# TensorE's order in the first attention stage: weighing the values ahead of the other slots' moves

### What is the reference?

```python
def stieltjes_attention(Q, K, V, scale, causal, q, num_iter):   # q = 1, num_iter = 4
    s = jnp.einsum('bhnd,bhmd->bhnm', Q, K) * scale
    lam = s_masked.max(-1) + 1.0
    for _ in range(num_iter):
        d = jnp.maximum(lam[..., None] - s, EPS)
        w = jnp.where(mask, d ** (-q), 0.0)
        f = w.sum(-1) - 1.0
        fp = -q * jnp.where(mask, d ** (-q - 1.0), 0.0).sum(-1)
        lam = lam - f / fp
    p = jnp.where(mask, d ** (-q), 0.0)      # d of the last lam
    p = p / p.sum(-1, keepdims=True)
    return jnp.einsum('bhnm,bhmd->bhnd', p, V)
...
x = _layernorm(x + _L0_attn_ref(x, L0_attn_Wqkv, L0_attn_Wo), axis=-1)   # 16 heads of 8, n = 256
x = _layernorm(x + _L0_ffn_ref(...), axis=-1)
x = _layernorm(x + _L1_attn_ref(...), axis=-1)
x = _layernorm(x + _L1_ffn_ref(...), axis=-1)
```

### Which lines change?

In the loop over the slots, `weigh_values` now stands directly behind `score` of its slot. Before, it stood behind the moves and turns of all three slots. For slot 2 the place is the same as before; for slots 0 and 1 it is now ahead of what the later slots do in that step. In the tail, where no scores are made, it stays where it was. The other engines' orders are as before.

```diff
@@ -511,6 +511,9 @@
                             if not (isinstance(use, int) and use == 0):
                                 pe.wait_ge(wT_ready[s], use * 2)
                             score(pair, s, u, chunk)
+                            for ended in finished(i, step, first, tail, 0):
+                                if ended[0] == s:
+                                    weigh_values(ended[2], s, *ended[1:2], *ended[3:])
                         elif phase == 1:
                             pe.wait_ge(lam_ready[s], use + 1)
                             move(s, chunk, c["ident"], lam[s], dist_ready[s])
@@ -522,7 +525,8 @@
                         else:
                             turn_weights(s, use)
                     for s, use, pair, at, u, chunk in finished(i, step, first, tail, 0):
-                        weigh_values(pair, s, use, at, u, chunk)
+                        if tail:
+                            weigh_values(pair, s, use, at, u, chunk)
                     for job, n, u, start in jobs(i, step, first, last, tail):
                         if job == TURN_X:
                             turn_x(n, u, i + 1 + (1 - u), False)
```

### What did one profiled run look like?

One profiled execution on the slowest core, in us unless ns is written; L12 is line 12 of the kernel. 1 busy time (PEld: TensorE's weight loads), 2 busy tenths in 40 slices (PEclk: granted clock), 3 DMA queues, 4 the chain that ended last, 5 costly groups with the idle time before them and its releaser, 6 DMA issues. The chain is left out here.

```text
span 5564.9 us, 94109 instructions
## 1 busy us (share of the span) xinstructions
PE 4532.7 (81%) x32180; PEld 3220.3 (58%) x32180; DVE 3229.0 (58%) x10586; ACT 3025.2 (54%) x6487; POOL 361.5 (6%) x491
## 2 busy tenths in 40 slices
PE   6877777777777878728199999999799999997998
PEld 4555555555555555627066666666455555566775
DVE  5777777777777777500355555555444444444444
ACT  5777777777777677303055555555355555553222
POOL 0000000000000000041511111111100000000000
PEclk9889999999999898669599999999899999997999
DMA  0000000000000001012100000000000000000001
GB/s 14 10 8 9 9 9 9 9 9 9 9 9 9 9 9 45 1 57 77 44 1 0 0 0 0 0 0 0 3 5 5 4 4 4 4 4 16 0 0 30
DMA packets 115156, 61.76 MB, mean 11 GB/s; under 512 B 50848, under 2 KB 108960, under 8 KB 114976
## 3 DMA queue, kind: packets, MB, share of 16 engines
q1 hardware_dynamic: 108960, 46.23, 3.3%
q0 software_dynamic: 6016, 13.64, 0.8%
HBM read 26.06 MB, written 18.87 MB: 8 GB/s over the span
## 5 line engine op out<-in xcount | busy, mean ns | idle before, releaser
L568 ACT ACTIVATE s_root<-s_dist,ones 128x1024 f32<-128x1024 f32 x720 | 797.8, 1113 | 551.5 <-PE s_dist L490 548.0
L639 DVE BATCH_NORM_STATS2 s_st<-s_w 128x6 f32<-128x512 f32 (+7 forms) x2048 | 791.5, 446 | 344.2 <-ACT s_w L575 341.2
L490 PE MATMUL s_dist<-s_step_hi,ident_h 128*128 128x512 f16 (+7 forms) x2048 | 381.9, 307 | 492.2 <-DVE s_step_hi L655 491.9
L575 ACT ACTIVATE s_w<-s_root 128x512 f32<-128x512 f32 x1152 | 661.8, 621 | 18.3
L1467 ACT ACTIVATE mla_att<-mla_scores,mla_peak 128x128 f32<-128x128 f32 (+1 forms) x1024 | 340.3, 429 | 473.5 <-DVE mla_peak L1539 473.5
L1477 ACT ACTIVATE gqa_attT<-gqa_scores 128x512 f32<-128x512 f32 x384 | 208.4, 594 | 585.8 <-PE gqa_scores L1430 585.8
L490 PEld LDWEIGHTS s_dist<-s_step_hi,ident_h 128*128 128x128 f16 x2048 | 160.2, 104 | 632.5 <-DVE s_step_hi L655 591.3
L1539 DVE TENSOR_REDUCE mla_peak<-mla_scores 128x4 f32<-128x1024 f32 (+1 forms) x192 | 234.8, 1223 | 489.4 <-PE mla_scores L1420 489.4
L1467 ACT ACTIVATE gqa_att<-gqa_scores,gqa_peak 128x128 f32<-128x128 f32 (+1 forms) x1024 | 417.1, 443 | 22.3 <-DVE gqa_peak L1539 22.3
L1762 PE MATMUL mla_scores<-mla_kM,mla_qT 128*128 128x512 f32 x768 | 383.6, 622 | 13.1 <-DMA mla_kM<-mla_kT 13.1
L1539 DVE TENSOR_REDUCE gqa_peak<-gqa_scores 128x4 f32<-128x1024 f32 (+1 forms) x192 | 235.0, 1224 | 255.9 <-PE gqa_scores L1420 255.9
(11 more groups left out here) (241 smaller groups left out, 8213.3 us busy)
## 6 DMA issues: line engine op xcount, KB each, us to landing
s_qM<-s_qT SPq DMA_DIRECT2D x512, 8.0 KB
mla_kM<-mla_kT SPq DMA_DIRECT2D x512, 8.0 KB
slots<-s_slot_zeros SPq DMA_DIRECT2D x8, 640.0 KB, 6.1
s_rows<-slots SPq DMA_DIRECT2D x40, 128.0 KB, 2.2
done<-s_res POOLq DMA_DIRECT2D x40, 128.0 KB, 2.2
s_xin<-in_L_attn_x SPq DMA_DIRECT2D x32, 128.0 KB, 2.3
s_xres<-in_L_attn_x SPq DMA_DIRECT2D x32, 128.0 KB, 2.2
s_w<-in_L_ffn_W SPq DMA_DIRECT2D x16, 256.0 KB, 3.4
```

What stands on the lines that cost most here:

```text
L490: last = pe.matmul(interleaved(dist[s], mu)[:, at:at + keys, :], identity[:, :], broadcast_middle(values[:, unit:unit + 2], keys), start=F ...
L568: act.activation(root[s][:, :], dist[s][:, :], ACT.Abs_reciprocal_sqrt, bias=c["ones"][:, 0:1])\
L575: act.activation(w[s][:, part], root[s][:, part], ACT.Square).then_inc(w_ready[s], 1)
L639: last = dve.bn_stats(st[s][:, unit:unit + 2, :].rearrange("p h c -> p (h c)"), w[s][:, at:at + 2 * keys_of(b)])
```

### What were the times without the change?

| | |
|---|---|
| time, median of 3 runs | 5568.58 us (5556.02 to 5575.94) |
| profiled execution, its own time | 5566.52 us |
| its span | 5564.9 us |
| TensorE (PE) busy | 4532.7 us (81%) |
| VectorE (DVE) busy | 3229.0 us (58%) |
| ScalarE (ACT) busy | 3025.2 us (54%) |
| mean granted TensorE clock | 0.929 |

### Faster or slower?

New time over old: 1.0343, so slower.

The changed kernel took 5750.86 us against 5558.88 us before (medians of six runs each): a ratio of 1.0343, 95% interval 1.0319 to 1.0367. One run of the changed kernel was slow (6010.49 us, mean clock 0.80) and doesn't enter the ratio. By the ratio the loss is 191 us. The forecast was 5592 us, at most 5632.

What follows compares the result with a forecast made beforehand. No single engine was taken to bound the stage: TensorE, ScalarE and VectorE wait for one another in a ring. 1.8 + 1.2 - 1.3 = 1.7 us a pair, times 16, about 25 us slower: 5592 us, from 5550 to 5632.

Steps and rivals of the forecast that it cites:

- The sum: Losses of 1.8 and 1.2 us less a gain of 1.3 us: 1.7 us a pair, about 25 us over 16 pairs.
- Slot 1's steps: Where slot 1 begins, three times a pair, slot 2's move and root come behind the weighing: about 1.8 us a pair lost.
- The gain of 1.3 us where nothing presses: Slot 0 begins without pressure: the first-lambda move comes earlier and removes ScalarE's wait of 1.29 us.
- The loss of 1.2 us in the step with VectorE's job: Slot 0 begins behind a late TensorE: slot 2's move and root come 1.1 us later, and VectorE passes that on.
- Nothing at the loop's return: At the pass of the loop no cost or gain was expected, since VectorE resumes late there anyway.
- The strongest way to the other side: ScalarE's wait falls away in all 48 steps where slot 0 begins, slot 1's losses are absorbed: about 5525 us; faster 0.17.

### Why was the prediction wrong?

**The main cause.** The kernel became 3.4% slower (1.0319 to 1.0367) because TensorE ran more of the first attention stage at half clock: 801 us of it, against 324 before. With the clock held up by matmuls that add zeros, in six places of each seven steps, the changed order took 5574.26 us and the old order with the same additions 5531.35: 0.6 to 0.8% are left of 3.4. Most of that lies at the loop's return, where TensorE stands for 3.5 us only in the kernels with the additions.

**Slower, but not for the reason given.** The forecast was 5592 us, by 25 us for the order at full clock. The direction came out right, and that was luck: at least four fifths of the loss is a fall of the clock that the forecast didn't have. (A pair of sequences takes 21 steps, 0 to 20. Slot 0 begins in steps 0, 7 and 14, slot 1 in steps 2, 9 and 16, and there the weighing now comes ahead of other slots' moves.) What the order costs by itself is small, as forecast, but not settled. With the clock held, the 19 steps from 2 to 20 took 1.12 us a pair more; where they ran wholly at full clock, 0.3 us more. Over 16 pairs that is some 5 to 18 us (an estimate), against the 25 of the forecast. The price at the loop's return, in steps 0 and 1, stays open, since there the additions bring a stand of their own; without them these two steps grew by 0.85 us a pair, half clock included.

**The step that failed: every TensorE row was priced at full clock.** The sum took the weighing at 1.92 us and the moves at 0.6 us a half, from rows at full clock, though the profile before showed a clock of 0.93, so that half clock already had a share in the stage. It didn't ask what the new order does to that share. At half clock the weighing took 3.4 to 3.7 us and a move's half 1.05 us. What the new order places ahead of the other slots' moves thus nearly doubles when the clock is down, and ScalarE's wait behind it, 2.19 us before, was 5.6 us. This term, left out, was at least some 150 us of the 191: the rest is the 43 us between the two orders with the additions, and part of those came with the additions.

**Slot 1's steps: the mechanism right, the places not.** The forecast was that TensorE stands at slot 1's weighing until VectorE has read the shared bank, and that slot 2's move and root come behind it: 1.8 us a pair, as 0.7, 0.7 and 0.4. TensorE did stand there, 1.53 us. With the clock held, the three places (steps 2 and 3, 9 and 10, 16 and 17) cost +0.26, +1.90 and -0.07 us. The sum, 2.1 us, is near the forecast, but by luck: in two places a delay of slot 2's root was made good in the next step, since ScalarE takes both roots together, and the middle one cost more than all three were to.

**Slot 0's steps.** The gain of 1.3 us where nothing presses was right: steps 14 and 15 became 1.46 us shorter, and 1.32 us with the clock held. The loss of 1.2 us in the step with VectorE's job was wrong: that step, 7, grew by 0.86 us at full clock, but the next gave back 1.69, and with the clock held the two together became 0.2 us shorter. Without the additions they grew by 2.48 us, all by half clock (12.4 us for step 7 at half, 6.97 at full). "Nothing at the loop's return" was wrong, and again by the clock: in 9 of the 14 passes in the middle, step 1 had 6.8 us of half clock and took some 10.2 us, where most passes before took some 8.4 us at full clock. The steps whose order didn't change (4 to 6, 11 to 13, 18 to 20) took 0.5 us a pair more with the clock held, and weren't in the sum.

**The strongest way to the other side** (5525 us: the first-lambda move comes earlier in all of slot 0's steps, and slot 1's losses are absorbed) had two true parts. At full clock steps 7 and 8 became 0.8 us shorter and steps 14 and 15 became 1.3 us shorter, and two of slot 1's three losses were absorbed. The third took the gain away.

**What stays open.** Why the clock falls more often in the new order isn't settled. With slot 0's weighing alone early the kernel was 1.4% slower (0.7 to 2.2) and with slot 1's alone 5.4%, more than with both, so the falls don't add up by place; matmuls of zeros at slot 1's weighing alone brought back only about a quarter. With slot 1's alone the pattern locks in: 12 of the 14 passes in the middle took 160.4 us each, with 71.7 us of half clock in each. The number of TensorE's stands doesn't tell the kernels apart: in the stage it stood for more than 1 us 268 times before and 275 times after, while the clock fell 66 and 113 times. Ahead of one fall in the changed kernel it stood for 1.53 and 1.42 us before two moves:

```profile
1020.12 0.61 PE L490 MATMUL s_dist<-s_step_hi,ident_h 128*128 128x256 f16 x4 [1.53 <-DVE s_step_hi L659]
1020.57 0.60 PE L490 MATMUL s_dist<-s_step_lo,ident_h 128*128 128x256 f16 x4
1022.59 1.04 PE L490 MATMUL s_dist<-s_step_hi,ident_h 128*128 128x512 f16 x2 [1.42 <-DVE s_step_hi L659]
```

The first move's half takes 0.61 us, the second's 1.04: the clock fell between them. The kernel before has waits like these too, and at times kept its full clock through them for 123 us. That more work in TensorE's waits lifts the clock is shown by the matmuls of zeros: in the old order 0.94 became 0.98, in the new one 0.85 became 0.95. By the Trainium skill, page "TensorE: Matmul & The Clock Gate", Part 1, a gate sets the array's rate by how busy it has been of late, and to one of two rates. The traces agree, and show no third level.

### What carries over to other kernels?

Where engines wait for one another in a ring and the profile shows a mean granted clock under 1 in the stage, an order of TensorE's work has two prices, one at each clock level (the weighing took 1.92 or 3.66 us here), and a long block put ahead of short ones that others wait for has its high price just when the clock is down. Count the time at half clock in the clock line before and after any change of order; a test with harmless matmuls in the waits, in both orders, tells in one pair of runs whether the order or the clock is to blame. Look then at every place where the two test kernels still differ, since the additions can bring a wait of their own, as at the loop's return here. A busy time that grows with the same instructions (4532.7 to 4725.5 us here) is the sign to look for.

### What did the runs show of the hardware?

Useless work made a kernel faster: with 1148 matmuls of zeros in its trace the old order went from 1 to 0.9956 (0.9926 to 0.9985) and the changed one from 1.0343 to 1.0016. Zeros as operands served for it.

And in these kernels the clock isn't a matter of long gaps. With slot 1's weighing alone early, TensorE stood for more than 3 us only 3 times in the stage, yet the clock fell 168 times and 1113 of 2550 us were at half. In the changed kernel it was 12 such stands and 113 falls.

With matmuls added at six places of the loop, TensorE stood for some 3.5 us at each of the loop's 13 returns. Without them, or with those at one place alone, it didn't. Why is not shown.
